# Four paced half-piece loads in flight instead of three, in a Hough-transform and Haar-wavelet kernel

## What was changed

The constant `UNDER_WAY` goes from 3 to 4. With it there are four semaphores instead of three, half n waits for half n - 4, halves 0 to 3 (all of pieces 9 and 10) go out once pieces 7 and 8 have landed, and everyone who waits for a paced piece waits on the four counts. No instruction of a computing engine and no transfer is added or taken away.

```diff
@@ -157,7 +157,7 @@
 
 EARLY, Z_SLOTS = 2, 3
 SLOTS = (0, 1, 2, 3, 0, 1, 4, 5, 6, 2, 3, 0, 1, 4, 5, 6, 2)
-BEHIND_ZT, PACED, LATE, UNDER_WAY = 6, 9, 16, 3
+BEHIND_ZT, PACED, LATE, UNDER_WAY = 6, 9, 16, 4
 ACT_LOOKS = (0, 1, 2, 3, 4, 5, 6, 7, 8, 9, 10, 11, 12, 13, 16)
 DVE_LOOKS = ((14, 15),)
 ACT_FIRST, ACT_BACK, ACT_SOON = 2, 4, 9
```

## What the kernel has to compute

```python
def forward(x, W_to, b_to, vote, W_filt, b_filt, gamma_f, beta_f, W_cat, b_cat, W_from, b_from, gamma, beta):
    y = conv1x1(x, W_to, b_to)
    total = jnp.maximum(vote.sum(axis=0), 1.0)
    ht = jnp.einsum('bcp,pq->bcq', relu(y).reshape(B, 32, P), vote) / total
    z = conv(ht.reshape(B, 32, 89, 30), W_filt, pad=((4, 4), (0, 0))) + b_filt
    z = relu(batchnorm(z, gamma_f, beta_f))
    iht = jnp.einsum('bcq,pq->bcp', z.reshape(B, 32, 89 * 30), vote).reshape(B, 32, 32, 32) / 32
    h2 = conv(jnp.concatenate([y, iht], axis=1), W_cat, pad=((1, 1), (1, 1))) + b_cat
    return batchnorm(x + conv1x1(h2, W_from, b_from), gamma, beta)

# then, on its result x:
fused = relu(bn(conv1x1(concat(haar_dwt(x)), fusion_w, fusion_b)))
spatial = sigmoid(conv7x7([mean_c(fused), max_c(fused)])) * fused
channel = sigmoid(mlp(avg(spatial)) + mlp(max(spatial))) * spatial
out = haar_idwt(relu(bn2(conv1x1(channel, proj_w, proj_b)))) + x
```

## The kernel as it stood

| what | value |
|---|---|
| time, median of 3 runs | 110.29 us (109.85 to 112.72) |
| the profiled execution's own time | 109.73 us |
| span of its slowest core (core 2) | 107.5 us (104.7 to 107.5 over the cores) |
| TensorE matmul busy | 97.1 us, 90% |
| VectorE, ScalarE, GpSimd busy | 66.5, 53.0, 17.3 us |
| granted TensorE clock, mean, cores | 0.985 to 0.997 |
| DMA moved | 25.13 MB, mean 234 GB/s |
| chain that ended last | PE 71%, DMA 13%, SPq 6%, DVE 3%, ACT 2%, issue 2% |
| core 2 from 73 to 83 us | DMA engines busy 0.59, 167 GB/s |
| core 2 from 83 to 91 us | DMA engines busy 0.72, 225 GB/s |

### Profiler output for the unedited kernel

How to read it: one execution, slowest core, us unless ns; L and a number is a source line. 1 busy time by engine, 2 the same in 40 slices (tenths; PEclk the granted TensorE clock), 3 DMA queues, 4 the chain that set the end, 5 groups by cost and what they waited for, 6 DMA issues and landing times.

```text
span 107.5 us, 3012 instructions; the slowest of 8 cores (104.7 to 107.5 us)
## 1 busy us (share of the span) xinstructions
PE 97.1 (90%) x1252; PEld 70.0 (65%) x1252; DVE 66.5 (62%) x167; ACT 53.0 (49%) x106; POOL 17.3 (16%) x51
## 2 busy tenths in 40 slices
PE   6989998798999999999999999999999999998700
PEld 4511266694939996894559999766662888885500
DVE  0005179885974968978579899493007732774790
ACT  0022077482447203446699674669227659734500
POOL 7600000000600000000000059990000250000000
PEclk9999999999999999999999999999999999999995
DMA  1999999999999999996029999983783757800014
GB/s 14 169 309 267 296 316 294 310 349 349 309 355 317 319 318 339 339 335 247 27 58 332 265 271 294 370 360 108 213 251 75 256 161 241 294 8 0 3 38 173
DMA packets 8241, 25.13 MB, mean 234 GB/s; under 512 B 1304, under 2 KB 1696, under 8 KB 7456
## 3 DMA queue, kind: packets, MB, share of 16 engines
q1 hardware_dynamic: 7792, 21.78, 64.3%
q0 software_dynamic: 432, 3.12, 9.1%
HBM read 24.37 MB, written 0.52 MB: 232 GB/s over the span
## 4 chain that ended last, share of the span: by engine, by line
PE 71%; DMA 13%; SPq 6%; DVE 3%; ACT 2%; issue 2%; DVEq 0%
PE psum L675 19%; DMA raw<-votec 13%; PE psum L663 12%; PE psum L765 12%; PE psum L617 8%; PE psum L813 5%; SPq L449 3%; PE psum L865 2%; PE psum L595 2%; PE psum L586 2%; PE psum L640 1%; PE psum L911 1%; SPq L440 1%; PE psum L883 1%; DVE mix L414 1%
## 5 line engine op out<-in xcount | busy, mean ns | idle before, releaser
L663 PE MATMUL psum<-ht,w_rho_r 128*128 128x360 f32 (+1 forms) x72 | 13.6, 338 | 0.5 <-ACT ht L981 0.5
L663 PEld LDWEIGHTS psum<-ht,w_rho_r 128*128 128x128 f32 x72 | 11.8, 188 | 2.7 <-issue 1.4
L765 PEld LDWEIGHTS psum<-tiles,zT 128*128 128x128 f32 x84 | 12.0, 189 | 1.5 <-ACT zT L981 0.8
L765 PE MATMUL psum<-tiles,zT 128*128 128x288 f32 (+9 forms) x84 | 13.0, 314 | 0.0
L617 PE MATMUL psum<-ring,rT 128*128 128x160 f32 (+7 forms) x96 | 11.9, 278 | 0.2 <-ACT rT L981 0.2
L617 PEld LDWEIGHTS psum<-ring,rT 128*128 128x128 f32 x96 | 11.1, 191 | 0.5 <-ACT rT L981 0.4
L675 PE MATMUL psum<-pad_i,w 32*32 32x512 f32 x288 | 10.9, 595 | 0.0
L675 PE MATMUL psum<-pad,w 32*32 32x512 f32 x288 | 10.2, 598 | 0.0
L1322 DVE BATCH_NORM_STATS2 xst<-X 128x6 f32<-128x512 f32 x16 | 10.0, 679 | 0.0
L586 PE MATMUL psum<-X,wto 128*32 128x512 f32 x32 | 9.0, 597 | 0.6 <-DMA X<-x 0.6
L675 PEld LDWEIGHTS psum<-pad_i,w 32*32 32x32 f32 x288 | 6.7, 103 | 3.4 <-issue 0.5
(11 more groups left out here) (197 smaller groups left out, 158.6 us busy)
## 6 DMA issues: line engine op xcount, KB each, us to landing
xh<-xt SPq DMA_DIRECT2D x4, 1024.0 KB, 10.4
X<-x SPq DMA_DIRECT2D x7, 512.0 KB, 14.0
early_piece<-rest SPq DMA_DIRECT2D x4, 512.0 KB, 14.5
piece_z<-rest SPq DMA_DIRECT2D x3, 512.0 KB, 11.2
piece_z<-rest SPq DMA_DIRECT2D x6, 256.0 KB, 3.7
tiles<-votet POOLq DMA_DIRECT2D x1, 1084.0 KB, 13.4
tiles<-votet POOLq DMA_DIRECT2D x1, 1082.0 KB, 17.5
piece_r_sb<-rest SPq DMA_DIRECT2D x2, 512.0 KB, 8.8
```

The lines of the kernel that those rows point to most:

```text
L663: mm = nc.tensor.matmul(o[:, :, c0:c0 + CSEG + pads], w_rho_r[:, wl, s, :], ht4[:, hl, b, :, CZ - CSEG - pads:CZ], start=(first and s == 0 ...
L765: return nc.tensor.matmul(bank[NR * g + r][:, :].rearrange("p (y x) -> p y x", x=WW)[:, y0:y1, x0:x1], zT[:, g, c, l, w, :, :].rearrange(" ...
```

## On the chip

Change in run time: +1.2%.

The changed kernel took 111.07 us (median of 5 runs, 110.23 to 112.49) beside 109.85 us (109.36 to 112.72) for the kernel before on the same chip. The ratio is 1.0124 with a 95% interval of 1.0068 to 1.0181: a little over 1% slower, clear of noise. The spans of the profiled executions are 107.5 us before (its slowest core is core 2) and 109.6 us after (core 6); the mean over the eight cores went from 106.0 to 107.0 us.

What follows compares the result with a forecast made beforehand. The prediction took TensorE to bound the kernel, with the last convolution and then a tail of short steps on the path. Removed 0 and added 0 left the 110.29 us of before, taken as 110.2 us, range 109.3 to 111.2 us.

Steps and rivals of the forecast that it cites:

- That the pacing would get faster: SyncE's paced loads: a fourth half in flight shortens the 17.7 us of 14 halves by some 4 us, an upper bound.
- That no computing engine waits for a paced piece behind the convolution: ScalarE's and VectorE's looks behind the convolution: none waits for a load, so 0 us is removed from the path.
- Added: 0: On the chain of waits through TensorE's convolution and the tail: the change adds 0 us.
- The stated way to a slower time: ScalarE's first tail step slips, denser traffic slows the convolution's neighbours: about 2.5 us, to 112.8 us; over 2% slower: 0.03.

## Looking back

### Why the prediction of no change was wrong

The main cause of the measured loss is that a fourth 256 KB load under way makes TensorE's own instructions arrive later, and TensorE then stands still near the end of the 3x3 convolution or in the Gram matmuls behind it. The loads in question are the paced ones: half pieces of the part of the vote matrix that is only checked for zeros, each issued when an earlier one has landed. With everything the same but three halves under way again, the time was 1.0006 of before (interval 0.9978 to 1.0034), where the change gave 1.0124 (1.0068 to 1.0181). With four under way but an eighth of the bytes in each, two runs gave 0.991 and 0.994 of before; with eight whole halves under way two runs gave 1.048 and 1.060.

The amount under way orders the stages too. The table has means over the eight cores of one profile each, in us; the first column is when the third instruction packet lands, counted from the copy of the first voted-back image, with which the convolution stage begins, and the second is that stage and the Gram stage together.

| paced loads | packet lands | two stages |
|---|---|---|
| four under way, an eighth of the bytes | 16.75 | 24.2 |
| three under way | 17.2 to 17.3 | 24.4 to 24.6 |
| four under way | 17.8 | 25.2 to 25.3 |
| eight under way | 19.0 | 28.3 |

In 19 gaps at one Gram matmul TensorE resumed 1.26 to 1.59 us behind the end of a packet of 16,384 bytes on the instruction queue. The idle times of this kind in the convolution are all at one matmul too, 128 matmuls earlier.

The predicted time of 110.2 us with a range up to 111.2 us was not far off from the measured 111.07 us, but its sum said that nothing changes on the path, and the time moved by 1.2% clear of noise. Step by step:

- **That the pacing would get faster: right.** The prediction put the gain at about 4 us of 17.7 at most. The issues took 14.0 us on the slowest core, 3.8 us less.
- **That no computing engine waits for a paced piece behind the convolution, so that earlier pieces bring nothing: right for the slowest core.** On one core of the kernel before, a look (the pass in which ScalarE sums a piece) waited 1.02 us for its load, and the square root behind it came 1.14 us later than on the others. The change took this away, which is worth nothing as long as that core isn't the slowest.
- **"Added: 0": the step that failed.** The prediction asked which instruction reads the loaded data, found none on TensorE's path, and priced the added traffic there at nothing. But TensorE's instructions come over the same DMA engines: the profile's page lists their queue with a share of the same 16. The mean of the two stages rose by 0.62 us, of which about 0.05 us belongs to a wait of another kind (below), and by 2.17 us from the slowest core of one profile to the slowest of the other. The hint stood in the trace of before: on five of its eight cores TensorE had an idle time of 0.25 to 0.71 us in the Gram matmuls, released by "issue", in the middle of an unbroken run of one kind of matmul. On the core that the prediction read, it was the 0.25 us.
- **The stated way to a slower time: wrong mechanism.** It had the first paced piece come more than 2.35 us later, past ScalarE's slack (the time it then waits for TensorE anyway), and 112.8 us. ScalarE's wait for it was 2.40 instead of 2.06 us and 2.01 us of slack remained. It named denser traffic too, but as a burden on the convolution's neighbours and not on TensorE.
- **The clock was left out.** Some of the stalls are followed by a stretch at half clock. On the slowest core of the changed kernel this made 110 Gram matmuls take 4.54 instead of about 2.9 us, the largest single part of what that core lost.
- **A small term of another kind: about +0.15 us on every core.** The change was described as adding no instruction to a computing engine, but it adds two semaphore waits to VectorE's stream, ahead of its look at the last pair of pieces. They lengthened the stage from the square root to the last VectorE instruction from 14.08 to 14.24 us. With four halves under way and six waits as before it was 14.08 us again, and with two waits (one for each piece) too. It is about 0.0015 of the time; why it appears 4.8 us behind the look, at VectorE's first step on the output, stays open.

Four things are not settled. How a packet waits behind queued data inside the DMA engines is inferred from the order of the kernels and was not seen as such. The size of the loss has one clear measurement, 1.0124; on the chip of the other runs the changed kernel was not run, and its nearest relative there, the same with six waits on VectorE, gave 1.004 in two runs. Why one stall is followed by half clock and a longer one is not was not found. And part of what the slowest core of the changed profile lost, some 0.4 us in the convolution (an estimate from a core that had such a wait and no other), was a wait for the copy of a voted-back image, which ScalarE made only after a look at a piece that landed late. That piece had landed at 70.86 us, before this core issued its first paced load at 73.45 us. The same wait came on two cores with three halves under way and on three cores with an eighth of the bytes, so the fourth half doesn't explain it; whether other cores' traffic had a part was not tried.

### What to carry to other kernels

Data that no engine waits for still had a price here: keep background loads thin where TensorE runs a long stream of short matmuls, because its instructions come over the same DMA engines. Before deepening a prefetch, look on every core for idle time of TensorE that is put down to "issue" in the middle of a loop; where it was there at the present depth, more came with a greater one, and on some cores a stretch at half clock behind it. A stall shorter than the drawn length of a matmul (0.59 us here) shows as no idle time at all, so compare the length of the whole stage over the cores as well. And read the slowest core together with the others: the one shown first may be the one that suffers least at the disputed place.

### What the runs showed of the hardware

- TensorE's instructions came in packets of 16,384 bytes; where it stalled at a packet boundary, TensorE went on 1.22 to 1.59 us after a packet's end. At one Gram matmul, on the cores that had it, the gap was 0.16 to 0.71 us with three 256 KB loads under way, 0.24 to 1.26 us with four and 0.86 to 4.09 us with eight; with 32 KB loads no core had it.
- More loads under way did not move the bytes in proportion: the median landing time of a half was 3.7 us with three (core 2), 4.4 us with four (core 6) and 6.1 us with eight (core 0), each on the slowest core of its profile.
- Behind some of the stalls the granted clock fell from 2.4 to 1.2 GHz: at 0.50 in the stretch from 86 to 88 us of core 6 with four under way, and from 90 to 94 us of core 2 with eight, where TensorE had been busy 2.97 of the 7 us ahead of it. With four under way and six waits, a core that lost 0.91 us at one matmul kept its clock.
